# A decoder layer: logarithm and reciprocal deviation kept in PSUM, the high part of the next input rounded by ScalarE, two reorderings in the last stage

**Profiler page.** The page is one execution under the profiler, slowest core; times in us unless marked ns, Lnnn a source line. Parts: engine busy times, 40 slices in busy tenths (PEclk is TensorE's granted clock), DMA queues, the critical chain, the costliest instruction groups (busy, mean ns, idle before and its releaser), DMA issues. The chain is left out here.

```text
span 1016.7 us, 28110 instructions
## 1 busy us (share of the span) xinstructions
PE 887.1 (87%) x9208; PEld 738.7 (73%) x9208; DVE 827.1 (81%) x1622; ACT 578.2 (57%) x1204; POOL 595.7 (59%) x665
## 2 busy tenths in 40 slices
PE   3688988988673899999999999999855999999996
PEld 2587888888562677777777777777634788888985
DVE  3689999999847778888888888888836788888884
ACT  0676666666331577878888888877642223323331
POOL 3878878877668656666666666666012444444332
PEclk9799999999985999999999999999985999999999
DMA  4101101100234877777777777777303000000001
GB/s 140 37 11 36 37 21 33 36 18 18 55 74 117 191 178 183 192 194 189 190 192 192 193 191 187 189 185 183 89 4 105 3 22 6 23 23 23 23 19 36
DMA packets 84279, 97.54 MB, mean 96 GB/s; under 512 B 33091, under 2 KB 77317, under 8 KB 81029
## 3 DMA queue, kind: packets, MB, share of 16 engines
q1 hardware_dynamic: 84212, 96.69, 37.6%
HBM read 68.63 MB, written 27.87 MB: 95 GB/s over the span
## 5 line engine op out<-in xcount | busy, mean ns | idle before, releaser
L1132 DVE TENSOR_REDUCE nm<-bank 112x1 bf16<-112x375 f32 (+1 forms) x352 | 244.7, 720 | 47.5 <-PE bank L1032 46.6
L1166 ACT ACTIVATE PT<-bank 128x448 f32<-128x448 f32 x384 | 205.0, 546 | 63.8 <-PE bank L1045 57.7
L1032 PE MATMUL bank<-KS,QS 126*112 126x375 bf16 x512 | 145.2, 336 | 8.2 <-DMA QS<-q_parts 4.4
L1045 PE MATMUL bank<-QS,KS 127*128 127x112 bf16 x1536 | 139.8, 214 | 2.8 <-ACT PT L1166 2.3
L1562 POOL TENSOR_TENSOR hT<-h,hT 128x448 fp32r<-128x448 f32 x64 | 79.2, 1272 | 103.7 <-DVE hT L125 103.7
L1045 PEld LDWEIGHTS bank<-QS,KS 127*128 127x128 bf16 x1536 | 95.8, 98 | 37.5 <-ACT PT L1166 10.3
L527 PE MATMUL bank<-qh,kh 128*112 128x112 f32 x640 | 78.4, 272 | 31.5 <-DVE aT L639 31.5
L125 POOL CAST kp<-kf 128x375 bf16<-128x375 f32 x64 | 31.9, 499 | 118.7 <-DMA k_parts<-kp 55.1
L132 PEld LDWEIGHTS bank<-w,hT 128*112 128x112 f32 x768 | 92.2, 175 | 12.2 <-issue 6.0
L1010 PE MATMUL bank<-PT,V 128*17 128x112 f32 (+1 forms) x3072 | 99.6, 262 | 0.1
L132 PE MATMUL bank<-w,hT 128*112 128x256 f32 x768 | 96.9, 282 | 3.1 <-POOL hT L1562 2.9
(11 more groups left out here) (182 smaller groups left out, 1998.9 us busy)
## 6 DMA issues: line engine op xcount, KB each, us to landing
k_parts<-kp SPq DMA_DIRECT2D x32, 562.5 KB, 5.1
KS<-k_parts SPq DMA_DIRECT2D x32, 562.5 KB, 5.4
KS<-k_parts SPq DMA_DIRECT2D x32, 375.0 KB, 6.0
ctxr<-in_ctxT SPq DMA_DIRECT2D x32, 187.5 KB, 3.1
KS<-k_parts SPq DMA_DIRECT2D x32, 187.5 KB, 6.2
q_parts<-qp SPq DMA_DIRECT2D x16, 336.0 KB, 3.6
QS<-q_parts SPq DMA_DIRECT2D x32, 168.0 KB, 5.8
xT<-in_xT SPq DMA_DIRECT2D x16, 224.0 KB, 2.8
```

What stands on the lines that cost most here:

```text
L1032: mm = pe.matmul(mx_bank[bank_of(g, h - first)][0:S, 0:SC], QS[kk][jj][0:SHIFT_ROW, h, :], KS[kk][jj][0:SHIFT_ROW, h, :], start=True, stop ...
L1045: mm = pe.matmul(st_bank[slot % 2][:, i * S:(i + 1) * S], KS[k][j][:, u * 4 + i, CHUNK[c]:CHUNK[c] + 128], QS[k][j][:, u * 4 + i, :], star ...
L1132: dve.tensor_reduce(nm[:, first:first + n], src, AX.X, ALU.max, negate=True).then_inc(s["max_done"], 1)
L1166: act.activation(PT[(j * SLOTS + slot) % RING][:, :], st_bank[slot % 2][:, 0:W], ACT.Exp).then_inc(s["pt_done"], 1)
```

**Old kernel.**

| what | before |
|---|---|
| time, median of 3 runs | 1019.66 us (1017.63 to 1021.75) |
| the profiled execution | 1018.53 us, span 1016.7 us |
| stage 1 | about 25 to 260 us of the span |
| stage 2 | about 250 to 750 us |
| stage 3 | about 765 us to the end |
| busy in 100 to 125 us | PE 23.30, DVE 24.50, ACT 16.02, POOL 18.78 us, granted clock 1.00 |
| busy in 875 to 900 us | PE 23.96, DVE 19.99, ACT 7.20, POOL 10.31 us, granted clock 1.00 |
| start of the lg products of two successive groups in stage 1 | 104.40 and 119.54 us |

**Computes.**

```python
x = layernorm(x + gla(x))            # stage 1
x = layernorm(x + cross_attn(x, ctx))  # stage 2, 16 heads
x = layernorm(x + ffn_with_token_weights(x))  # stage 3

def gla(x):                          # 2 heads of 128
    v, q, lg = split(x @ W_in.T, 3)
    q = silu(q); k = 1 - sigmoid(lg); g = log_sigmoid(lg)
    S_t = exp(g_t)[:, None] * S_(t-1) + k_t[:, None] * v_t[None, :];  o_t = q_t @ S_t
    o = o * sigmoid(x @ W_g1.T @ W_g2.T)
    return (o - mean) * rsqrt(var + eps) * ln_w @ W_out.T

def ffn_with_token_weights(x):       # m1, m2: outer products of 16 of x's own tokens
    h = gelu(x @ W1.T + scale * x @ m1.T + b1)
    return h @ W2.T + scale * h @ m2.T + b2
```

**Modification.**

1. `rstd` lies in the first four columns of PSUM bank 7 (`o_bank`) instead of SBUF, and the normalisations of `on` and `x1` are `scalar_tensor_tensor` with a broadcast operand instead of `tensor_scalar`. The o products wait until `on` and `x1` have been made.
2. ScalarE's logarithm of the lg half goes back into `lg_bank` in PSUM, and the scan reads it there. Logarithm and final exponential are done in two instructions each, the one of the lg half after the copy of x1T. The next lg products wait for the scan and that exponential.
3. The high part of the next input is made by ScalarE between the two parts of `dec`, at the end of its step; before, GpSimd made it at the start of its step. GpSimd still makes the low part, first in its step.
4. In stage 3 VectorE makes `spread` between the two additions of r3, and the high part of the next x before `tm`.

```diff
--- before.py
+++ after.py
@@ -382,7 +382,6 @@
     xp = [[m.gla[f"xp{k}{i}"] for i in range(2)] for k in range(2)]
     xr = [sb(f"xr{k}", [S, 2, E]) for k in range(2)]
     pre, ex = m.gla["pre"], m.gla["ex"]
-    lp = ex
     sg, kk, cum, dist, dec = (m.gla[n] for n in ("sg", "kk", "cum", "dist", "dec"))
     qq = [m.gla[f"qq{k}"] for k in range(2)]
     kh = [sb("kh0", [128, LEVELS, SEG, S]), m.kh1[:, :].rearrange("p (l g s) -> p l g s", l=LEVELS, g=SEG)]
@@ -401,7 +400,6 @@
     st = sb("st", [S, 2, 2, 6])
     mv = sb("mv", [S, 2, 2, 2])
     lnv = sb("lnv", [S, 2, 2])
-    rstd = sb("rstd", [S, 2, 2])
 
     names = ("keep_here w_here w_in_high w_in_low w_g1_high w_g1_low x_high x_low zeroed hats_zeroed lnw_folded q_ps lg_ps v_ps g1_ps gate_ps a_ps o_ps onT_ps att_ps x1T_ps "
              "pre_lg pre_q e_done l_done f_done k_done q_done cum_done dist_done dec_done hats_done a_masked "
@@ -412,6 +410,7 @@
     xr_in = [sem(f"g_xr_in{k}") for k in range(2)]
     q_bank, lg_bank, v_bank, g1_bank, gate_bank, a0, a1, o_bank = m.bank
     a_bank = [a0, a1]
+    rstd = o_bank[0:S, 0:4].rearrange("p (i b) -> p i b", i=2)
     N = GROUPS
 
     def kinds(g):
@@ -457,7 +456,8 @@
                 if there(g + 2, N):
 
                     pe.wait_ge(s["x_low"], g + 3)
-                    after(pe, s["pre_lg"], g + 2)
+                    after(pe, s["cum_done"], g + 2)
+                    after(pe, s["f_done"], (g + 2) * 2)
                     for h in range(H):
                         for e in range(KE):
                             mm = product(pe, lg_bank[:, h * GT:(h + 1) * GT], [w[:, e, 2 * E + h * D:2 * E + (h + 1) * D] for w in w_inp],
@@ -542,7 +542,8 @@
 
                     pe.wait_ge(s["a_masked"], g * LEVELS + LEVELS)
                     pe.wait_ge(s["v_sb"], g + 1)
-                    after(pe, s["og_done"], g)
+                    after(pe, s["on_done"], g)
+                    after(pe, s["x1_done"], g - 1)
                     for b in range(2):
                         for h in range(H):
                             j = h * 2 + b
@@ -583,14 +584,14 @@
                         dve.wait_ge(s["rstd_done"], g)
                         after(dve, s["onT_ps"], g - 1)
                         for b in range(2):
-                            ts = dve.tensor_scalar(on[:, b, :], og[:, b, :], mv[:, 0, b, 0:1], rstd[:, 0, b:b + 1], ALU.subtract, ALU.mult)
+                            ts = dve.scalar_tensor_tensor(on[:, b, :], og[:, b, :], mv[:, 0, b, 0:1], rstd[:, 0, b:b + 1].to_broadcast([S, E]), ALU.subtract, ALU.mult)
                         ts.then_inc(s["on_done"], 1)
                     if there(g - 2, N):
                         dve.wait_ge(s["rstd_done"], g)
                         after(dve, s["x1T_ps"], g - 3)
                         after(dve, s["x1_kept"], g - 3)
                         for b in range(2):
-                            ts = dve.tensor_scalar(x1[k][:, b, :], r1[:, b, :], mv[:, 1, b, 0:1], rstd[:, 1, b:b + 1], ALU.subtract, ALU.mult)
+                            ts = dve.scalar_tensor_tensor(x1[k][:, b, :], r1[:, b, :], mv[:, 1, b, 0:1], rstd[:, 1, b:b + 1].to_broadcast([S, E]), ALU.subtract, ALU.mult)
                         ts.then_inc(s["x1_done"], 1)
 
                 if there(g - 2, N):
@@ -659,13 +660,13 @@
 
                     if isinstance(g, int) and g == -2:
                         dve.wait_ge(s["keep_here"], 16)
-                    dve.wait_ge(s["l_done"], f + 1)
+                    dve.wait_ge(s["l_done"], f * 2 + 1)
                     after(dve, s["dist_done"], f * 2)
-                    dve.tensor_tensor_scan(cum[:, :, :].rearrange("p g s -> p (g s)"), keep[:, :], lp[:, 0, :], 0.0, ALU.mult, ALU.add).then_inc(s["cum_done"], 1)
+                    dve.tensor_tensor_scan(cum[:, :, :].rearrange("p g s -> p (g s)"), keep[:, :], lg_bank[:, 0:W], 0.0, ALU.mult, ALU.add).then_inc(s["cum_done"], 1)
                 masked(1)
                 if there(f, N):
 
-                    dve.wait_ge(s["f_done"], f + 1)
+                    dve.wait_ge(s["f_done"], f * 2 + 1)
                     after(dve, s["hats_done"], f - 1)
                     dve.tensor_tensor(qq[k][:, :, :].rearrange("p g s -> p (g s)"), q_bank[:, 0:W], sg[:, 1, :], ALU.mult).then_inc(s["q_done"], 1)
                 masked(2)
@@ -711,14 +712,14 @@
 
                     act.wait_ge(s["pre_lg"], f + 1)
                     act.wait_ge(s["pre_q"], f + 1)
-                    after(act, s["cum_done"], f)
                     act.activation(ex[:, :, :], pre[:, :, :], ACT.Exp, scale=-1.0).then_inc(s["e_done"], 1)
                     act.wait_ge(s["e_done"], f + 1)
-                    act.activation(lp[:, :, :], ex[:, :, :], ACT.Ln, bias=m.one[:, :]).then_inc(s["l_done"], 1)
-                    act.wait_ge(s["l_done"], f + 1)
+                    act.activation(lg_bank[:, 0:W], ex[:, 0, :], ACT.Ln, bias=m.one[:, :]).then_inc(s["l_done"], 1)
+                    act.activation(ex[:, 1, :], ex[:, 1, :], ACT.Ln, bias=m.one[:, :]).then_inc(s["l_done"], 1)
+                    act.wait_ge(s["l_done"], f * 2 + 2)
                     after(act, s["k_done"], f)
                     after(act, s["q_done"], f)
-                    act.activation(sg[:, :, :], lp[:, :, :], ACT.Exp, scale=-1.0).then_inc(s["f_done"], 1)
+                    act.activation(sg[:, 1, :], ex[:, 1, :], ACT.Exp, scale=-1.0).then_inc(s["f_done"], 1)
                 if there(n, N):
                     act.wait_ge(s["v_ps"], n + 1)
                     after(act, s["o_ps"], n - 1)
@@ -739,27 +740,34 @@
                     act.activation(m.x1T[:, :, bass.ds((g - 2) * GT, GT)], v_bank[:, 0:W].rearrange("p (k n) -> p k n", k=KE), ACT.Copy).then_inc(s["x1T_sb"], 1)
                 if there(f, N):
 
-                    act.wait_ge(s["f_done"], f + 1)
+                    act.wait_ge(s["cum_done"], f + 1)
+                    act.activation(sg[:, 0, :], lg_bank[:, 0:W], ACT.Exp, scale=-1.0).then_inc(s["f_done"], 1)
+                    act.wait_ge(s["f_done"], f * 2 + 2)
                     after(act, s["hats_done"], f)
                     act.activation(kk[:, :, :].rearrange("p g s -> p (g s)"), sg[:, 0, :], ACT.Identity, bias=m.one[:, :], scale=-1.0).then_inc(s["k_done"], 1)
                     act.wait_ge(s["dist_done"], f * 2 + 1)
                     after(act, s["hats_done"], f)
                     act.activation(dec[:, 0:SPLIT, :, :], dist[:, 0:SPLIT, :, :], ACT.Exp, scale=-1.0).then_inc(s["dec_done"], 1)
+                if there(g + 3, N):
+                    act.wait_ge(xT_in[nk], (half + k + 2) * 16)
+                    after(act, s["v_ps"], g + 2)
+                    apart(act, m)
+                    act.activation(xp[nk][0][:, :, :], xT[nk][:, :, :], ACT.Copy).then_inc(s["x_high"], 1)
+                if there(f, N):
                     act.wait_ge(s["dist_done"], f * 2 + 2)
                     act.activation(dec[:, SPLIT:LEVELS, :, :], dist[:, SPLIT:LEVELS, :, :], ACT.Exp, scale=-1.0)
                     act.activation(dec[:, LEVELS, :, :], dist[:, LEVELS - 1, :, :], ACT.Exp).then_inc(s["dec_done"], 1)
                 if isinstance(g, int):
                     early_scalar(act, g, m)
-            steps(act, -2, 4, N - 2, N + 2, step)
+            steps(act, -2, 4, N - 4, N + 2, step)
 
         @block.gpsimd
         def _(pool):
             def cut_x(q, k, value):
 
-                pool.wait_ge(xT_in[k], value)
-                after(pool, s["v_ps"], q - 1)
-                apart(pool, m)
-                high(pool, xp[k][0][:, :, :], xT[k][:, :, :]).then_inc(s["x_high"], 1)
+                if isinstance(q, int) and q == 0:
+                    pool.wait_ge(xT_in[k], value)
+                    high(pool, xp[k][0][:, :, :], xT[k][:, :, :]).then_inc(s["x_high"], 1)
                 pool.wait_ge(s["x_high"], q + 1)
                 pool.tensor_tensor(xp[k][1][:, :, :], xT[k][:, :, :], xp[k][0][:, :, :], ALU.subtract).then_inc(s["x_low"], 1)
 
@@ -1431,6 +1439,16 @@
                 cp = dve.tensor_copy(odd1[i][:, :, :, :].rearrange("p e q n -> p (e q n)"), even2[:, 0:KE * 96])
             cp.then_inc(s["zeroed"], 1)
 
+            def spread_rows(g):
+
+                dve.wait_ge(s["even2_in"], (g + 1) * LR * 16)
+                for r in range(LR):
+                    rows = slice(32 * r, 32 * r + 32)
+                    a = even2[rows, r:E:LR]
+                    src = bass.AP(tensor=a.tensor, offset=a.offset, ap=[list(a.ap[0]), [0, LR], list(a.ap[1])])
+                    tt = dve.tensor_tensor(spread[rows, :, :], src, own_rows[rows, :, :], ALU.mult)
+                tt.then_inc(s["spread_done"], 1)
+
             def step(g):
                 if there(g - 1, N):
 
@@ -1439,6 +1457,8 @@
                         dve.wait_ge(s["y_ps"], (g - 1) * 2 + y + 1)
```

(21 more changed lines are left out.)

**Effect.** Change in run time: -1.2%.

| | before | with the change |
|---|---|---|
| time, median | 1018.64 us (1017.63 to 1021.75, 4 runs) | 1006.79 us (1005.83 to 1007.59, 4 runs) |
| ratio | 1 | 0.9878, 95% interval 0.9852 to 0.9904 |
| span of the profiled execution | 1016.7 us | 1005.8 us |

The change makes the kernel 1.2% faster, by 11.9 us. This is the first part of the page after the change, busy time of each engine in us.

What follows compares the result with a forecast made beforehand. VectorE set stage 1's pace, then a loop through ScalarE would (14.3 us per group); TensorE bounds the last stage. Gains of 12 us and 5.6 us sum to 17.6 us, giving 1002 us, range 992 to 1012.

Steps and rivals of the forecast that it cites:

- its two terms: Stage 1 gains 0.8 us per group, 12 us over about 15 groups; the last stage gains 5.6 us.
- That PSUM operands end the stall on VectorE: Stage 1: scan and two x1 normalisations lose their stall against GpSimd, about 0.7 and 1.5 us per group.
- That the rounding of the next input on ScalarE closes a loop which then sets the period: Stage 1: lg to dec 12.3 us, then rounding 0.55, subtraction 1.14, hand-offs 0.3: 14.3 us per group, not 15.14.
- The last stage: TensorE's 0.80 us wait for odd goes, hT waits shrink a little: 0.8 us in 7 groups, 5.6 us.
- The way to a slower kernel: Stage 1 loop longer, stall stays, 15.7 us per group; no last-stage gain: 1028 us; slower given 0.05.

**Why the direction was right and half of the sum was not.**

The main cause of the 11.9 us is the last stage: 9.6 us between the traces. With its two reorderings alone the kernel took 8.5 us less (ratio 0.9917, interval 5.5 to 11.4 us), and its last stage 8.0 us less. Stage 1 gave 3.5 us net, out of two large effects against each other. Operands in PSUM, with the split instructions that belong to them, make it about 25 us faster (with them and the last stage, but the rounding left on GpSimd, the kernel took 987.95 us, ratio 0.9672, against 0.9917 for the last stage alone). The rounding of the next input on ScalarE takes 21 us of it back (0.9672 against 0.9878; 18.8 us between the medians). I had forecast 12 us from stage 1 and 5.6 from the last stage, 1002 us; the total, 1006.8 us, came nearer than its two terms. That is luck in part: I had stage 1 8.5 us too high and the last stage 4.0 us too low, and the two errors partly cancel.

**That PSUM operands end the stall on VectorE: right.** The scan went from 1.79 to 1.08 us and the two x1 normalisations from 2.38 to 0.87, within 0.1 us of what was said. That GpSimd is the cause was shown from both sides for the scan. With the rounding alone moved, the scan, still with SBUF operands, found GpSimd idle and took 1.08 us; with its data in PSUM and GpSimd at work it took 1.08 as well. With rstd back in SBUF and tensor_scalar again, all else as changed, the x1 operations took 3.60 us, each of the two ended 0.15 us after a GpSimd product, and the kernel took 1038.87 us. Place and operation were changed together there, so for the normalisations it is not shown that the PSUM operand alone does it. The Trainium skill, SBUF — State Buffer, section Who interferes with whom, has VectorE and GpSimd share one pair of SBUF ports as an exclusive lock, taken by tensor_scalar in its two-port modes and, for reading, by an operation with two SBUF inputs; the traces agree (1.79 us for the scan and 2.38 for the pair of tensor_scalar beside GpSimd). It has the lock held for one instruction, while here, with rstd back in SBUF, the first x1 operation alone took 2.46 us from 117.28 us on and ended behind the third of the back-to-back GpSimd products that ran from 117.11 to 119.59 us, and the measurement decides.

**That the rounding of the next input on ScalarE closes a loop which then sets the period: right, its length too short.** The loop goes from lg through the gate, the scan, dec, the rounding and the low part to the next lg. I added it up to 14.3 us; it is 14.60. From lg to the end of dec 12.76 us were measured and not 12.3. VectorE's wait for the gate products ends 0.13 us after them, which I had left out (from lg to the clamp of the gate, `gpre`, 7.45 us before and 6.02 after, 1.43 saved and not 1.6). Behind that clamp the first masked copy starts later (0.84 us after the clamp's start instead of 0.60), so that from the clamp to the scan it takes 1.11 us instead of 0.86. With the rounding left on GpSimd and all else as changed, the period is 13.65 us and TensorE and VectorE are both busy 24.8 of 25 us; so the loop costs nearly 1 us per group. I had taken the gain over 15 groups; there are 12 periods between the first input in full step and the last.

**The filling of the pipeline: the step that was missing.** I worked with the period only. ScalarE rounds an input only behind the first part of dec, and while the pipeline fills TensorE has too few other products to cover that. So TensorE waited 8.46 and 6.97 us for inputs 1 and 2 instead of 4.98 and 4.89, and input 3 started 5.7 us later. With these two rounded by GpSimd at once, and nothing else changed, the kernel took 998.6 us instead of 1006.8. This one omission, 5.7 us, is most of the 8.5 us between my 12 us and the 3.5 in stage 1.

**The last stage: right in mechanism, size too small.** I took the wait of 0.80 us that the matmul row shows for odd and let the wait for hT count for almost nothing, 5.6 us in all. A group became 1.47 us shorter. What these waits cost stands at the weight loads: 1.01 us for odd and 0.46 for hT, together 1.47, where the matmul rows show 0.80 and 0.24. With spread put back behind the statistics and the x cast kept early, the period was 28.16 us, 0.84 above 27.32, with a wait of 0.82 us for hT at the weight loads (0.60 at the matmul row), as the x cast then lay beside GpSimd's last subtraction of hT, which took 1.51 us instead of 1.14. So more than half of the gain, 0.84 us, hangs on the earlier spread once the x cast has moved, and I had priced it at close to nothing.

**The way to a slower kernel** that I named, a loop that keeps the old stall and takes 15.7 us, did not occur, since the stall was gone. It is a real one: the rounding moved without the PSUM operands gives a period of 16.8 us and 1046.65 us, 2.7% slower than before. GpSimd's products then end later, and the x1 normalisations beside them take 3.59 us instead of 2.38.

**What to carry to other kernels.**

Moving work to an idle slot of another engine is priced by the loop that the work then lies in, and not by the slot: this rounding fits into a pause of ScalarE and costs 2% all the same, because the next step cannot begin before it. Price the filling of the pipeline apart from the period: a wait that other products cover in the steady steps stands bare at the start. On TensorE, read what a wait costs at the weight loads too, as the matmul row alone can show less: 0.80 us there against 1.01 here for the same wait.

**What the runs showed of the hardware.**

- A VectorE operation with SBUF operands only can be held through several GpSimd instructions in a row: of two tensor_scalar of 112x256 the first took 2.46 us, past the ends of three GpSimd products, and both took 3.60 us, ending 0.15 us after GpSimd's last product. Two scalar_tensor_tensor with a PSUM operand took 0.87 us.
- The stall depends on the moment as much as on the operation. The same scan of 128x448 with SBUF operands takes 1.08 us beside an idle GpSimd and 1.79 us beside a busy one. Moving only the rounding to ScalarE took the stall off the scan and lengthened that of the normalisations from 2.38 to 3.59 us.
- The subtraction of evens on VectorE (32x1024) went from 3.02 to 1.22 us in stage 3, and the cast of tmp from 0.89 to 2.15 us. GpSimd's subtraction of x (2.38 and 2.12 us) lay beside the evens before, and lies beside the cast now (it starts at 877.16 us, the cast at 877.37): the stall was not removed there but moved, and TensorE is busy 27.32 of 27.32 us beside it.
- GpSimd is held as well: its subtraction of hT (128x448) took 1.51 us instead of 1.14 when VectorE's cast of x, with SBUF operands only, came to lie beside it, and TensorE's wait for it grew by 0.36 us.
